# One macaron block on eight cores: outputs written in transposition order, woven weight rows, a head read from PSUM, new orders

### What is the reference?

```python
def ffn(x):                       # channel mix
    x_prev = shift_by_one_token(x)
    xr = mu_r * x + (1 - mu_r) * x_prev
    xk = mu_k * x + (1 - mu_k) * x_prev
    return sigmoid(xr @ W_r.T) * (square(relu(xk @ W_k.T)) @ W_v.T)

def attn(x):                      # linear attention with a decay per head
    q, k = elu(x @ W_Q.T) + 1, elu(x @ W_K.T) + 1
    v = x @ W_V.T
    for each token t and head h:
        S = gamma[h] * S + outer(k[t], v[t])
        z = gamma[h] * z + k[t]
        out[t] = (q[t] @ S) / (q[t] @ z + EPS)
    return (out * sigmoid(x @ W_g.T + b_g)) @ W_O.T

x = x + 0.5 * ffn(layernorm(x))
x = x + attn(layernorm(x))
x = x + 0.5 * ffn(layernorm(x))
```

### Which lines change?

Seven things. `outputs` writes `y` so that the 32-column blocks that `y_flip` transposes lie one behind another (for chunks 6 and 7, so that TensorE's transposition gives the same order of features), and the reciprocal is written twice over for it. The host permutes ("weaves") the rows of the gate's weight and bias and the columns of W_O to the new order. `prev_k` of group 0 reads the turned data in PSUM, not the copy `xt`, and comes ahead of the copy. The second half of group 0 and the small constants are loaded from ScalarE's queue. The second of the two runs of `warm` has 8 products in place of 11. `norm:1` goes from VectorE to ScalarE. All orders are new.

```diff
 PE_ORDER:
-warm:12 turn:0 warm:11 ffn_k:0a ffn_k:0b turn:1 ffn_r:0 ffn_v:0a ffn_v:0b turn:2 ...
+warm:12 turn:0 warm:8 ffn_k:0a ffn_k:0b ffn_v:0a ffn_r:0 turn:1 ffn_v:0b turn:2 ...
-state:0 numer:0 k:3 ffn_v:3 ffn_r:3 b_turn:2 numer:1 state:1 scores:2 q:4 v:4 k:4 q:5 scores:3 numer:2 state:2 g:2
-k:5 g:3 g:4 b_turn:3 numer:3 state:3 scores:4 g:5 q:6 k:6 project:0 g:6 scores:5 numer:4 state:4 project:1 k:7 g:7
-q:7 v:5 project:2 scores:6 numer:5 state:5 v:6 project:3 turn:4 scores:7 numer:6 state:6 v:7 project:4 turn:5
-y_turn:6 numer:7 project:5 ffn_r:4 y_turn:7 ffn_k:4 project:6 turn:6 project:7 ...
+state:0 numer:0 scores:1 ffn_r:3 ffn_v:3 b_turn:2 numer:1 state:1 scores:2 q:4 g:3 k:4 q:5 scores:3 numer:2 state:2
+g:4 k:5 project:0 v:4 v:5 project:1 b_turn:3 numer:3 scores:4 state:3 k:6 q:6 k:7 numer:4 scores:5 state:4 v:6 q:7
+g:5 project:2 turn:4 project:3 scores:6 numer:5 state:5 g:6 g:7 ffn_k:4 v:7 scores:7 numer:6 state:6 project:4
+project:5 turn:5 y_turn:6 numer:7 ffn_r:4 y_turn:7 project:6 turn:6 project:7 ...
 ...
-            for z in range(Z):
-                sp.dma_start(X[:, z, :], x_d[0, :, z, :]).then_inc(s_x0[z], 16)
-            sp.dma_start(small[:, :], small_d).then_inc(s_small, 16)
+            sp.dma_start(X[:, 0, :], x_d[0, :, 0, :]).then_inc(s_x0[0], 16)
 ...
+            act.dma_start(X[:, 1, :], x_d[0, :, 1, :]).then_inc(s_x0[1], 16)
+            act.dma_start(small[:, :], small_d).then_inc(s_small, 16)
 ...
+                if j == 0:                                   # in turned
+                    act.wait_ge(s_mix["k"], done(0))
 ...
-                act.wait_ge(s_turned, done(j, half))         # in previous
+                act.wait_ge(*(filled("turn", 0) if m == "k" and j == 0 else (s_turned, done(j, half))))
 ...
+                    if j or m == "r":
+                        last = act.activation(mix[m][j % 2][:, k, :], xt[:, k, g * GT:(g + 1) * GT], ACT.Copy, scale=share[:, k:k + 1])
+                    else:
+                        last = act.activation(mix[m][0][:, k, 1:GT], tile("turn", 0)[:, k * GT:(k + 1) * GT - 1], ACT.Copy, scale=share[:, k:k + 1])
 ...
-                dve.reciprocal(rden[:, :, :], den[:, :, :]).then_inc(s_rden, 1)
+                dve.reciprocal(rden[:, :, :, :], den[:, :, :].rearrange("p e d -> p d e").unsqueeze(3).broadcast_to([P, PT, 2, 2])).then_inc(s_rden, 1)
 ...
-                dve.tensor_tensor(y[:, :].rearrange("p (d e v) -> p e d v", d=PT, e=2), num[:, :, :, 0:DK],
-                                  rden[:, :, :].unsqueeze(3).broadcast_to([P, 2, PT, DK]), ALU.mult).then_inc(s_y, 1)
+                if c < MOVED:
+                    order = y[:, :].rearrange("p (e b d f) -> p d e b f", e=2, b=2, d=PT)
+                else:
+                    order = y[:, :].rearrange("p (d f e b) -> p d e b f", e=2, b=2, d=PT)
+                dve.tensor_tensor(order, num[:, :, :, 0:DK].rearrange("p e d (b f) -> p d e b f", b=2),
+                                  rden[:, :, :, :].unsqueeze(4).broadcast_to([P, PT, 2, 2, ROWS]), ALU.mult).then_inc(s_y, 1)
 ...
-                dve.transpose(yf.rearrange("p (m d t) -> p m d t", m=BLOCKS, d=PT),
-                              y[:, :].rearrange("p (d j m) -> p m d j", d=PT, m=BLOCKS)).then_inc(s_yflip, 1)
+                dve.transpose(yf, y[:, :]).then_inc(s_yflip, 1)
 ...
+    def woven(w):
+        w = np.asarray(w)
+        return w.reshape(-1, BLOCKS, ROWS, *w.shape[1:]).swapaxes(1, 2).reshape(w.shape)
```

More of the change, by code:

```diff
@@ L31 @@
 PE_ORDER = """
-warm:12 turn:0 warm:11 ffn_k:0a ffn_k:0b turn:1 ffn_r:0 ffn_v:0a ffn_v:0b turn:2 ffn_k:1 ffn_r:1 ffn_v:1 b_turn:0
-turn:3 ffn_k:2 q:0 k:0 k:1 q:1 v:0 g:0 v:1 ffn_k:3 ffn_r:2 b_turn:1 scores:0 g:1 ffn_v:2 q:2 v:2 q:3 k:2 v:3 scores:1
-state:0 numer:0 k:3 ffn_v:3 ffn_r:3 b_turn:2 numer:1 state:1 scores:2 q:4 v:4 k:4 q:5 scores:3 numer:2 state:2 g:2
-k:5 g:3 g:4 b_turn:3 numer:3 state:3 scores:4 g:5 q:6 k:6 project:0 g:6 scores:5 numer:4 state:4 project:1 k:7 g:7
-q:7 v:5 project:2 scores:6 numer:5 state:5 v:6 project:3 turn:4 scores:7 numer:6 state:6 v:7 project:4 turn:5
@@ L37 @@
-y_turn:6 numer:7 project:5 ffn_r:4 y_turn:7 ffn_k:4 project:6 turn:6 project:7 ffn_k:5 ffn_v:4 ffn_r:5 turn:7 ffn_k:6
-ffn_r:6 ffn_v:5 ffn_k:7a ffn_k:7b ffn_v:6 ffn_r:7 ffn_v:7a ffn_v:7b
+warm:12 turn:0 warm:8 ffn_k:0a ffn_k:0b ffn_v:0a ffn_r:0 turn:1 ffn_v:0b turn:2 ffn_k:1 ffn_r:1 b_turn:0 ffn_v:1
+turn:3 g:0 k:0 q:0 k:1 g:1 q:1 ffn_k:2 v:0 v:1 b_turn:1 scores:0 ffn_r:2 k:2 v:2 q:2 ffn_v:2 ffn_k:3 k:3 q:3 v:3 g:2
+state:0 numer:0 scores:1 ffn_r:3 ffn_v:3 b_turn:2 numer:1 state:1 scores:2 q:4 g:3 k:4 q:5 scores:3 numer:2 state:2
@@ L39 @@
+g:4 k:5 project:0 v:4 v:5 project:1 b_turn:3 numer:3 scores:4 state:3 k:6 q:6 k:7 numer:4 scores:5 state:4 v:6 q:7
+g:5 project:2 turn:4 project:3 scores:6 numer:5 state:5 g:6 g:7 ffn_k:4 v:7 scores:7 numer:6 state:6 project:4
+project:5 turn:5 y_turn:6 numer:7 ffn_r:4 y_turn:7 project:6 turn:6 project:7 ffn_k:5 ffn_v:4 ffn_k:6 turn:7 ffn_r:5
+ffn_v:5 ffn_r:6 ffn_k:7a ffn_k:7b ffn_v:6 ffn_r:7 ffn_v:7a ffn_v:7b
 """
 ACT_ORDER = """
-rests:0 turned:0 prev_k:0 w_high:fr w_high:fk prev_r:0 relu:0a mix_r_high:0 square:0a relu:0b turned:1 prev_k:1
@@ L42 @@
[L42 to L51, removed]
@@ L52 @@
-mix_r_high:7a ffn_gate:6 square_high:6 mix_r_high:7b relu:7a relu:7b square_high:7a square:7b square_high:7b
-ffn_gate:7
+rests:0 prev_k:0 w_high:fk w_high:fr turned:0 prev_r:0 relu:0a square:0a relu:0b square:0b mix_r_high:0 norm:1
+w_high:k ffn_gate:0 turned:1 prev_k:1 prev_r:1 turned:2 prev_k:2 mix_r_high:1 decays:0 prev_r:2 relu:1 b_norm:0
+square:1 w_high:g ffn_gate:1 x_high:0 w_high:q turned:3 prev_k:3 prev_r:3 gates:0 k_neg:0 k_exp:0 w_high:v q_neg:0
+q_exp:0 mix_k_high:2 k_neg:1 k_exp:1 gates:1 q_neg:1 w_high:fv q_exp:1 relu:2 mix_r_high:2 square:2 square_high:2
@@ new lines @@
+values:0 w_high:o values:1 x_high:1 ffn_gate:2 k_neg:2 values:2 k_exp:2 mix_k_high:3 q_neg:2 q_exp:2 k_neg:3 relu:3
+mix_r_high:3 square:3 k_exp:3 square_high:3 q_neg:3 q_exp:3 gates:2 values:3 b_norm:2 x_high:2 ffn_gate:3 gates:3
+q_neg:4 q_exp:4 k_neg:4 k_exp:4 q_neg:5 q_exp:5 y_high:0 k_neg:5 gates:4 y_high:1 k_exp:5 values:4 x_high:3 values:5
+k_neg:6 y_high:2 k_exp:6 q_neg:6 k_neg:7 q_exp:6 k_exp:7 q_neg:7 q_exp:7 y_high:3 values:6 gates:5 turned:4 prev_k:4
+prev_r:4 mix_k_high:4 mix_r_high:4 gates:6 y_high:4 relu:4 values:7 square_high:4 gates:7 y_high:5 turned:5 prev_k:5
@@ L54 @@
+y_high:6 prev_r:5 y_high:7a ffn_gate:4 mix_k_high:5 y_high:7b turned:6 mix_r_high:5 prev_k:6 prev_r:6 relu:5
+mix_k_high:6 square:5 square_high:5 mix_r_high:6 relu:6 turned:7 prev_k:7 prev_r:7 mix_k_high:7a ffn_gate:5
+mix_r_high:7a mix_k_high:7b square_high:6 relu:7a mix_r_high:7b relu:7b ffn_gate:6 square_high:7a square:7b
+square_high:7b ffn_gate:7
 """
 DVE_ORDER = """
-stats:0a stats:0b moments:0 norm:0a norm:0b mix_k:0a stats:1 mix_k:0b moments:1 mix_r:0a mix_r:0b norm:1 stats:2
-mix_r_low:0 moments:2 w_low:fk square:0b mix_k:1 norm:2 mix_r:1 ffn_out:0a ffn_out:0b stats:3 b_stats:0a moments:3
@@ L58 @@
[L58 to L71, removed]
+stats:0a stats:0b moments:0 norm:0a norm:0b mix_k:0a mix_k:0b w_low:fr stats:1 moments:1 mix_r:0a mix_r:0b stats:2
+moments:2 mix_r_low:0 norm:2 ffn_out:0a residual:0a ffn_out:0b b_stats:0a mix_k:1 b_stats:0b mix_r:1 stats:3
@@ new lines @@
+b_moments:0 gammas:0 mix_k:2 mix_r_low:1 moments:3 mix_r:2 norm:3 w_low:g x_low:0 w_low:q ffn_out:1 mix_k:3 mix_r:3
+k_phi:0 w_low:v q_phi:0 mix_k_low:2 b_stats:1 k_phi:1 b_moments:1 k_flip:0 q_phi:1 b_norm:1 mix_r_low:2 mask:0
+w_low:o x_low:1 k_flip:1 mask:1 powers:0 w_low:fv square_low:2 k_phi:2 q_phi:2 masked:0 ffn_out:2 b_stats:2 k_flip:2
+k_phi:3 b_moments:2 q_phi:3 s_add:0 outputs:0 y_flip:0 k_flip:3 masked:1 x_low:2 ffn_out:3 b_stats:3 s_add:1
+outputs:1 gated:0 b_moments:3 masked:2 k_decay:2 q_decay:2 y_flip:1 k_phi:4 q_phi:4 b_norm:3 masked:3 q_phi:5 s_add:2
@@ new lines @@
+outputs:2 gated:1 y_flip:2 b_residual:0 q_decay:4 k_phi:5 k_flip:4 b_residual:1 gated:2 x_low:3 k_flip:5 masked:4
+outputs:3 y_flip:3 s_add:3 y_low:2 stats:4 k_phi:6 moments:4 k_flip:6 k_decay:4 q_phi:6 masked:5 outputs:4 k_phi:7
+s_add:4 gated:3 norm:4 q_phi:7 k_flip:7 b_residual:2 b_residual:3 y_flip:4 mix_k:4 stats:5 mix_r:4 moments:5
+mix_k_low:4 outputs:5 s_add:5 gated:4 y_flip:5 masked:6 k_decay:6 square:4 norm:5 gated:5 square_low:4 s_add:6
+masked:7 outputs:6 b_residual:4 b_residual:5 stats:6 gated:6 moments:6 mix_k:5 outputs:7 mix_r:5 gated:7a norm:6
@@ L72 @@
+gated:7b b_residual:6 stats:7a b_residual:7 stats:7b mix_k:6 moments:7 mix_r:6 mix_k_low:6 norm:7a norm:7b ffn_out:4
+mix_r_low:6 square:6 mix_k:7a mix_k:7b mix_r:7a mix_r:7b mix_k_low:7b ffn_out:5 mix_r_low:7a residual:5 square_low:6
+mix_r_low:7b square:7a ffn_out:6 square_low:7b residual:6 ffn_out:7a ffn_out:7b residual:7b
 """
 POOL_ORDER = """
-rstd:0 w_low:fr rstd:1 rstd:2 residual:0a residual:0b mix_r_low:1 b_rstd:0 rstd:3 w_low:k residual:1 w_low:g b_rstd:1
```

(37 more changed lines are left out.)

### What does the profiler show before the change?

One profiled execution on the slowest core, in us unless ns is written; L12 is line 12 of the kernel. 1 busy time (PEld: TensorE's weight loads), 2 busy tenths in 40 slices (PEclk: granted clock), 3 DMA queues, 4 the chain that ended last, 5 costly groups with the idle time before them and its releaser, 6 DMA issues.

```text
span 150.4 us, 4106 instructions; the slowest of 8 cores (146.6 to 150.4 us)
## 1 busy us (share of the span) xinstructions
PE 138.7 (92%) x1526; PEld 128.6 (85%) x1526; DVE 118.8 (79%) x262; ACT 86.8 (58%) x173; POOL 55.8 (37%) x82
## 2 busy tenths in 40 slices
PE   7898789999999999999769999999999599999990
PEld 7877578998999899999669999998899399999990
DVE  1469989999699998973966749794999678789962
ACT  3188999979823827054636063255062473899940
POOL 4153394852000162021650703333255193260461
PEclk9999999999999999999968999999999959999999
DMA  2799700001500000171030046120142000000224
GB/s 73 211 322 346 235 7 2 0 0 24 120 0 0 0 4 4 25 170 22 2 74 0 4 101 144 39 52 20 34 110 58 19 4 0 0 0 4 70 70 139
DMA packets 8946, 9.44 MB, mean 63 GB/s; under 512 B 1120, under 2 KB 7520, under 8 KB 8928
## 3 DMA queue, kind: packets, MB, share of 16 engines
q1 hardware_dynamic: 8928, 9.19, 22.5%
HBM read 4.47 MB, written 1.05 MB: 37 GB/s over the span
## 4 chain that ended last, share of the span: by engine, by line
PE 52%; DVE 16%; issue 11%; ACT 6%; SPq 5%; POOL 4%; DMA 3%; POOLq 1%; DVEq 0%; ACTq 0%
PE ring L879 40%; SPq L350 3%; PE ps_num L1031 3%; PE ps_qk L1002 3%; PE ring L911 2%; DVE xn_f L700 2%; DMA X<-x 2%; SPq L342 2%; POOL rs L455 1%; DVE raw_ L831 1%; DVE raw_ L779 1%; DVE X L395 1%; PE ps_num L1024 1%; DVE bn L685 1%; DMA yt<-raw_ 1%
## 5 line engine op out<-in xcount | busy, mean ns | idle before, releaser
L417 POOL TENSOR_TENSOR yl<-yg,yh 128x512 fp32r<-128x512 f32 x7 | 9.0, 1287 | 18.8 <-issue 9.9
L609 ACT ACTIVATE gate<-ring,half_b 128x256 f32<-128x256 f32 x16 | 6.7, 471 | 10.8 <-PE ring L879 6.0
L592 ACT ACTIVATE ex_q<-ring 128x512 f32<-128x512 f32 x8 | 4.8, 596 | 14.1 <-PE ring L879 11.8
L409 POOL TENSOR_TENSOR qd<-phi_q,power 128x512 f32<-128x512 f32 x4 | 4.8, 1205 | 21.1 <-DVE power L664 16.9
L685 DVE BATCH_NORM_STATS2 bn<-X 128x6 f32<-128x256 f32 x24 | 9.2, 417 | 2.8 <-DMA X<-x 2.5
L429 POOL TENSOR_TENSOR kd<-kt,dmask 128x512 f32<-128x512 f32 x4 | 4.5, 1138 | 16.5 <-DMA kt<-raw_ 16.5
L847 DVE SCALAR_TENSOR_TENSOR yg<-gate,yt 128x512 f32<-128x512 f32 x6 | 4.1, 689 | 7.9 <-issue 6.0
L790 DVE TENSOR_TENSOR at<-ps_qk,dmask 128x512 f32<-128x512 f32 x16 | 10.2, 683 | 0.0
L1031 PE MATMUL ps_num<-vv,at 128*64 128x65 f32 x256 | 9.7, 231 | 0.1
L455 POOL TENSOR_TENSOR rs<-ve,m_half 128x2 f32<-128x2 f32 x12 | 8.3, 693 | 3.6 <-DVE ve L695 2.7
L1002 PE MATMUL ps_qk<-phi_q,phi_k 64*128 64x128 f32 x128 | 9.3, 285 | 0.0
(11 more groups left out here) (144 smaller groups left out, 440.7 us busy)
## 6 DMA issues: line engine op xcount, KB each, us to landing
kt<-raw_ SPq DMA_DIRECT2D x16, 128.0 KB, 2.7
yt<-raw_ SPq DMA_DIRECT2D x24, 64.0 KB, 2.2
out<-X SPq DMA_DIRECT2D x8, 128.0 KB, 1.8
X<-x SPq DMA_DIRECT2D x3, 256.0 KB, 6.1
phi_k<-w_k SPq DMA_DIRECT2D x1, 512.0 KB, 7.5
phi_q<-w_q SPq DMA_DIRECT2D x1, 512.0 KB, 8.3
qd<-w_v SPq DMA_DIRECT2D x1, 512.0 KB, 9.2
gate<-w_g SPq DMA_DIRECT2D x1, 512.0 KB, 10.7
```

Source lines behind the costliest of these rows:

```text
L417: eng.tensor_tensor(in_blocks(yl[c % 2], half), yg[:, :, cols_of(half)].rearrange("p n (d t) -> p n d t", t=ROWS), in_blocks(yh[c % 2], ha ...
L592: act.activation(ex[m][:, :, :], tile(m, i)[:, :].rearrange("p (d t) -> p d t", d=2), ACT.Relu, scale=-1.0).then_inc(s_neg[m], 1)
```

### How long did it take before?

| what | value |
|---|---|
| time, median of 3 (lowest to highest) | 152.43 us (151.52 to 152.44) |
| profiled execution: its own time, span of its slowest core (core 1) | 152.5 us, 150.4 us |
| spans of the eight cores | 146.6 to 150.4 us |
| mean granted TensorE clock, cores 0 to 3 / 4 to 7 (median) | 0.988 / 0.998 |
| busy: PE, DVE, ACT, POOL | 138.7 (92%), 118.8 (79%), 86.8 (58%), 55.8 (37%) us |
| chain that ended last, by engine | PE 52%, DVE 16%, issue 11%, ACT 6%, SP queue 5%, POOL 4%, DMA 3% |
| PE busy in 0 to 25 us / 25 to 60 us | 21.25 / 34.90 us |
| PE busy in 60 to 75 us / 75 to 105 us | 14.17 / 28.62 us |
| PE busy in 105 to 122 us / 122 to 141 us / 141 us to the end | 15.11 / 19.00 / 5.66 us |

### What was predicted before the run?

TensorE, busy for 92% of the span, was taken to bound the kernel. From 152.4 us, 0.7 for the head and 1.4 for the attention were subtracted, giving 150.3 us, range 147.8 to 152.9; faster by over 1% had chance 0.54.

### Faster or slower?

Change in run time: -2.8%.

| what | before | after |
|---|---|---|
| time, median of 4 (lowest to highest) | 152.44 us (151.52 to 153.22) | 147.34 us (146.77 to 147.44) |
| ratio, with its 95% interval | | 0.972 (0.966 to 0.977): faster |
| profiled execution: time, span of its slowest core | 152.5, 150.4 us (core 1) | 147.43, 145.9 us (core 2) |
| spans of the eight cores | 146.6 to 150.4 us | 144.7 to 145.9 us |
| mean granted clock, lowest to highest core | 0.977 to 0.998 | 0.994 to 1.000 |

An execution counts as slow, and is left out of ratios and of counts over several executions, where the cores of a die were held at a lower clock or the time is over 1.5% above the fastest of its kernel.

The account below looks back on a forecast made before the run.

Parts of the forecast that it names:

- the head: Start of the kernel, group 0: earlier load and mix make 1.0 us, of which 0.7 us was counted as saved.
- the attention: Attention part: a fifth of TensorE's waits and the slower products behind them, 1.4 us, was expected to be saved.
- of the 4.0 us of waits and the 3 us of slower products behind them I expect a fifth: Attention: TensorE's waits of 2.21 and 1.76 us and the slow stretches after them; 1.4 us expected saved.
- the flip: VectorE's transposition of y: contiguous columns bring 1102 ns to 692, gaining 0.41 us a chunk, 2.5 us over six.
- the new order moves waits as well as removing them: Attention: reason for counting only a fifth; one more wait of 2 us with 1.5 us of slow products makes 154 us.
- The write: Write of y in outputs: becomes scattered, at the price of the division if runs of 32 columns cost nothing.
- loading the second half of group 0 from a queue of its own: Head: this half, issued as second of two DMAs, can come about 0.4 us earlier.
- 0.6 for the copy: Head: the mix of group 0 starts at 8.70 us behind a copy of 0.60 us, which now comes after it.
- TensorE's work is the same but for three warm-up products: TensorE over the whole kernel: work unchanged except three warm-up products, which got no term in the sum.

### Why was the prediction right on the direction and short on the size?

The prediction was 150.3 us, from 147.8 to 152.9: 0.7 us for the head and 1.4 us for the attention. The kernel took 147.34 us. Faster was right; the gain was 5.1 us by the medians (3.5 to 5.1 by the ratio's interval), and the time fell below the range.

**The main cause.** The new orders, that is the new sequence of the steps and their new division among the engines, take away two waits of TensorE in the attention, and with them the falls of its clock to the lower of two levels. Before, each of the eight cores waited 1.92 to 2.35 us near 76 us and 0.40 to 1.91 us near 117 us, and four of them fell to the lower clock behind such a wait, the slowest one twice; after, no core waits over 0.45 us between 60 and 120 us, and none falls there. The new orders alone, with the old layout and the old head but with 8 warm-up products, took 148.23 us, a ratio to the kernel before of 0.980 (0.974 to 0.985), where the whole change has 0.972. The falls are the larger part: with the orders alone the median core without a fall spans 145.55 us against 146.2 in the kernel before run beside it, but the slowest core 146.2 against 149.1 (medians over the executions), and no core had a mean granted clock of 0.989 or less, as a single such fall leaves it. The other way round, one wait of 2.19 us put back into the finished kernel took 151.33 us, a ratio of 0.986 (0.983 to 0.989); seven of its eight cores fell to the lower clock behind it, at 1.5 us a fall. That the waits make the falls shows in the kernel before with its waits filled by repeated products: one of 80 cores had a mean clock of 0.989 or less, against 44 of 96 without the filling.

**The step that failed: "of the 4.0 us of waits and the 3 us of slower products behind them I expect a fifth".** The mechanism was named, and its size was wrong. Both waits and both stretches of slow products went from the slowest core, and its span fell by 4.5 us, about 4 of them without what the head still brings at 25 us (0.2 to 0.5 us): nearly three fifths of the 7.0 us, not one fifth. Two things were missed. First, most of the time waited was not slack that moves on to the next step; it came from the order. Before, VectorE stood 2.73 us at the gate of chunk 0, whose data had been queued behind another move, so that the gate came 7 us after the end of the flip, and `phi_q`, for which TensorE waited, came late. After, the flip is 5 us earlier, the move goes out next and the gate stands where its data has long landed. The new lists, known beforehand, showed all three: the order of the moves, the place of the gate, and the place of the flip. Second, the metric is the slowest of eight cores. In the profiled execution before, the falls came on cores 0 to 3 and not on 4 to 7, and the excess of the slowest over the cores without a fall was 3.5 us; after, it is 0.9. In the 19 executions of the kernel before that are counted beside the experiments the slowest core had a mean clock of 0.989 or less every time: a fall that strikes some of the cores some of the time is in nearly every run's time.

The fear that "the new order moves waits as well as removing them" was well founded. In this order it shows at the head, where TensorE waits 1.4 us for `mix_k` at 17 us on every core: its idle time fell by only 1.3 us in all, from 11.7 to 10.4. And with two gates of the kernel before moved by hand, the first wait went, a new one of 1.04 us appeared and the second passed to another engine (151.48 us, ratio 0.995). Filling the waits with repeated products took the falls away and brought no measurable gain (151.12 us, ratio 0.998), as the cores without a fall became 1.0 us longer (147.7 in place of 146.7 us in the median).

**The layout: the flip was forecast well, and is not on the path.** VectorE's transposition of `y` fell from 1102 to 706 ns, as forecast from the 692 of a like pass. The write costs no more with runs of 32 columns, as was assumed; for the two chunks that are turned on TensorE, with elements 16 bytes apart, it takes 1091 ns, which was not foreseen. Put back alone in the finished kernel the old layout took 147.71 us, a ratio of 0.970 (0.962 to 0.979), no slower. Alone in the kernel before the new one took 150.13 us, a ratio of 0.989 (0.981 to 0.997), with both waits in place; its cores without a fall were hardly faster than those before (146.4 and 146.7 us in the median over the executions) and 11 of 32 cores had a mean clock of 0.989 or less against 44 of 96, so how it gains there is not settled.

**The head: half was right.** Its 0.7 us were counted from 0.4 for loading the second half of group 0 from a queue of its own and 0.6 for the copy. Reading PSUM in place of the copy saves 0.8 us from normalisation to mix (2.26 in place of 3.05 us on average over the cores, against the new orders with the old head). The own queue brought nothing inside the span: the normalisation starts at 5.7 to 5.8 us on average in the four kernels that load from ScalarE's queue too, and at 5.4 to 5.6 in the seven that don't. So the mix starts 0.44 us earlier than in the new orders with the old head, and 0.2 us of that is left at 25 us (0.5 where the new layout is kept). The time outside the span, which the prediction left out, is 1.5 to 1.6 us in those four kernels and 1.9 to 2.2 in the seven: about 0.5 us, for a reason that stays open. With the old head alone put back, its loads and the copy but not the warm-up products, the kernel took 148.48 us, a ratio of 0.981 (0.974 to 0.988) in place of 0.972, 0.9% or some 1.4 us where 0.7 were forecast, about 0.5 of it outside the span; the intervals overlap, so the size is not settled.

**The warm-up products: passed over.** "TensorE's work is the same but for three warm-up products" took them for nothing. Put back alone in the finished kernel they took 148.86 us, a ratio of 0.984 (0.977 to 0.991) in place of 0.972, and the median span rose from 145.0 to 146.7 us, with something 100 us later: a 16 KB load from the instruction queue, by its size taken for part of TensorE's program, came while the last on-chip move of `y` was under way, and its gate came 5.9 to 6.8 us after the flip in place of 4.8.

**Open.** Which of the many moves in the orders carry the gain was not tried beyond the two gates, nor whether it is the sequence of the steps or the 42 that went to another engine. That the last 0.8% between the orders alone and the whole change belongs to the head and not to the layout is likely (0.981 without the head, 0.970 without the layout), not shown.

### What carries over to other kernels?

Where an engine works through a fixed list, look for the step that waits there for a slow transfer, and ask whether the change starts that transfer earlier or puts the step later: such a wait can go whole, and it is not to be discounted as if it always moved on. Price a wait of about 2 us on TensorE at itself and the slow products behind it (here 2.2 and 1.5 us), and on several cores count the fall nearly always, since the slowest core sets the time. Filling such a wait with idle work takes the fall away, but here cost as much as it gave. After a change in the number of instructions on a queue, look at where its program loads fall among the transfers.

### What did the runs show of the hardware?

- A wait of about 2 us does not lower TensorE's clock every time: behind the same 2.19 us wait seven of eight cores fell (3.88 us for five groups of products on one of them) and one did not (2.35 us). Before, waits of 2.21 to 2.29 us lowered it on three cores, and waits of 1.92 to 2.35 us left it on five.
- What by its size is TensorE's program came in 12 loads of 16 KB over the run; one that fell among the packets of a 256 KB on-chip move (four transfers of 64 KB) went with a gate 1.1 to 2.0 us later, and three products at the head decided whether it did. With the whole old head in the finished kernel it fell behind the move on one core, and that core alone had its gate in time (4.8 us after the flip). In one further execution with the three products three of eight cores spanned only 144.6 to 145.2 us: the collision isn't certain.
- VectorE's transposition of 128 x 512 takes 706 ns from contiguous columns and 1102 from scattered ones; a write of 128 x 512 with elements 16 bytes apart takes 1091 ns, in runs of 32 columns 692.
- With loads issued from a second engine's queue their data were not used earlier at the start of the program (5.7 to 5.8 us on average, against 5.4 to 5.6), and the time outside the span was about 0.5 us less.
- A whole die can lose clock with no wait ahead of it: with the old head in the finished kernel cores 4 to 7 were granted 0.81 for 8 us near 34 us, a share between the two levels of the falls.
